# Layer 0 feed-forward: the row normalisation and scaling on ScalarE, the row measurement elsewhere in VectorE's tile

**Profile.** One profiled execution on the slowest core, in us unless ns is written; L12 is line 12 of the kernel. 1 busy time (PEld: TensorE's weight loads), 2 busy tenths in 40 slices (PEclk: granted clock), 3 DMA queues, 4 the chain that ended last, 5 costly groups with the idle time before them and its releaser, 6 DMA issues. The chain is left out here.

```text
span 1614.1 us, 29377 instructions
## 1 busy us (share of the span) xinstructions
PE 1359.5 (84%) x7991; PEld 848.7 (53%) x7992; DVE 1073.3 (66%) x2437; ACT 777.6 (48%) x2322; POOL 635.6 (39%) x660
## 2 busy tenths in 40 slices
PE   4889995767679878899988999988995999978993
PEld 2555552445544344576555566554663666654662
DVE  5898987788658856322655888875334888864224
ACT  3667762444430035332106888843441888833331
POOL 3113422877667523473002111113444665214661
PEclk9999998898979959899997999988998999988997
DMA  4230003300010022497401000231442110411224
GB/s 156 73 110 23 22 9 101 112 0 0 1 52 0 1 84 76 130 304 239 125 10 45 25 22 22 98 124 35 135 127 76 60 52 26 173 56 56 85 84 163
DMA packets 96447, 124.80 MB, mean 77 GB/s; under 512 B 11117, under 2 KB 76464, under 8 KB 96112
## 3 DMA queue, kind: packets, MB, share of 16 engines
q1 hardware_dynamic: 85760, 95.80, 18.4%
q0 software_dynamic: 10608, 28.07, 5.9%
HBM read 91.31 MB, written 33.43 MB: 77 GB/s over the span
## 5 line engine op out<-in xcount | busy, mean ns | idle before, releaser
L702 ACT ACTIVATE l0a_prob<-l0a_ps_s,l0a_neg_max 128x128 f32<-128x128 f32 x512 | 137.6, 398 | 69.3 <-DVE l0a_neg_max L549 63.7
L702 ACT ACTIVATE l2a_prob<-l2a_ps_s,l2a_neg_max 128x128 f32<-128x128 f32 x512 | 138.3, 401 | 26.8 <-DVE l2a_neg_max L549 22.0
L1143 ACT ACTIVATE l3a_prob<-l3a_ps_s,l3a_neg_max 128x256 f32<-128x256 f32 x256 | 104.3, 481 | 34.3 <-DVE l3a_neg_max L1057 32.5
L208 POOL TENSOR_TENSOR ln_rstd<-ln_var_eps,minus_half 128x4 f32<-128x4 f32 (+1 forms) x14 | 23.1, 1659 | 243.0 <-POOLq L172 208.3
L549 DVE TENSOR_REDUCE l2a_neg_max<-l2a_ps_s 128x4 f32<-128x512 f32 x128 | 85.6, 683 | 20.0 <-PE l2a_ps_s L800 19.1
L489 POOL TENSOR_TENSOR l2a_k_head<-l2a_kT,head_of_row 128x512 f32<-128x512 f32 x32 | 33.1, 1055 | 159.3 <-DMA l2a_kT<-k_rows 159.3
L558 DVE COPY l0a_probT<-l0a_ps_t 128x512 f32<-128x512 f32 x128 | 84.6, 682 | 15.4 <-PE l0a_ps_t L812 15.2
L1057 DVE TENSOR_REDUCE l3a_neg_max<-l3a_ps_s 128x2 f32<-128x512 f32 x128 | 84.1, 680 | 13.9 <-PE l3a_ps_s L1194 12.7
L549 DVE TENSOR_REDUCE l0a_neg_max<-l0a_ps_s 128x4 f32<-128x512 f32 x128 | 85.3, 682 | 8.3 <-PE l0a_ps_s L800 7.5
L1765 PE MATMUL l1a_ps_y<-l1a_kv,l1a_tap 128*128 128x512 f32 x192 | 85.4, 608 | 3.7 <-POOL l1a_kv L1737 3.7
L489 POOL TENSOR_TENSOR l0a_k_head<-l0a_kT,head_of_row 128x512 f32<-128x512 f32 x32 | 32.6, 1039 | 137.1 <-DMA l0a_kT<-k_rows 137.1
(11 more groups left out here) (474 smaller groups left out, 3545.4 us busy)
## 6 DMA issues: line engine op xcount, KB each, us to landing
l1f_w_gu<-in_l1f_w_gu SPq DMA_DIRECT2D x32, 352.0 KB, 5.8
expert_results<-zeros SPq DMA_DIRECT2D x1, 8320.0 KB, 26.3
l1f_got<-expert_results SPq DMA_DIRECT2D x16, 512.0 KB, 4.4
expert_results<-l2f_y_sb SPq DMA_DIRECT2D x47, 128.0 KB, 1.7
l1f_w_d<-in_l1f_w_d SPq DMA_DIRECT2D x32, 176.0 KB
l2f_w_gu_all<-in_l2f_w_gu SPq DMA_DIRECT2D x1, 4096.0 KB, 14.3
l3f_w_gu_all<-in_l3f_w_gu SPq DMA_DIRECT2D x1, 4096.0 KB, 15.6
l3f_got<-expert_results SPq DMA_DIRECT2D x16, 256.0 KB, 5.5
```

The source lines that it names most:

```text
L702: last = act.activation(prob[4 * c + j][:, r * P:r * P + P], ps_s[j][:, r * P:r * P + P], ACT.Exp, bias=neg_max[:, j, r:r + 1])
L1143: last = act.activation(prob[4 * c + j][:, m * D:m * D + D], ps_s[j][:, m * D:m * D + D], ACT.Exp, bias=neg_max[:, j, m:m + 1])
```

**Old kernel.**

| what | before |
|---|---|
| median of 3 runs (lowest to highest) | 1614.89 us (1614.23 to 1620.14) |
| profiled execution: time / span | 1616.17 / 1614.1 us |
| mean granted TensorE clock | 0.931 |
| TensorE matmul busy | 1359.5 us (84%) |
| VectorE busy | 1073.3 us (66%) |
| ScalarE busy | 777.6 us (48%) |
| GpSimd busy | 635.6 us (39%) |

**Computes.**

```python
def act_quant(x, bits=8):
    qb = float(2 ** (bits - 1))
    scale = qb / jnp.clip(jnp.max(jnp.abs(x), axis=-1, keepdims=True), 1e-5)
    xq = jnp.clip(jnp.round(x * scale), -qb, qb - 1) / scale
    return x + jax.lax.stop_gradient(xq - x)
...
def bitlinear(x, w):
    return jnp.einsum('bsh,oh->bso', act_quant(x), weight_quant(w))
def h_bitlinear(x, w):            # fwht: normalised Walsh-Hadamard transform of a row
    return jnp.einsum('bsh,oh->bso', act_quant(fwht(x)), weight_quant(w))
...
gate = bitlinear(x, w_gate)       # 256 -> 1024
up = bitlinear(x, w_up)           # 256 -> 1024
return h_bitlinear(jax.nn.silu(gate) * up, w_down)   # 1024 -> 256
...
x = x + _L0_ffn_ref(_layernorm(x, axis=-1), L0_ffn_w_gate, L0_ffn_w_up, L0_ffn_w_down)
```

**Patch.** The normalisation of a row of x becomes a ScalarE activation, with scale `rstd` and a bias `shift` = -mean * rstd that VectorE prepares for several tiles at once. The multiplication by the reciprocal of the row's maximum and the addition of the rounding constant become a second ScalarE activation. VectorE keeps two pieces: `clip_x`, at the beginning of its step, for tile t + 3, and `measure_x` (maximum, reciprocal, dequantisation factors), for tile t + 4, after `scale_h` and ahead of `add_to_x`. ScalarE's step ends with `round_x` for tile t + 4 and `norm` for tile t + 5, behind `round_h`. The normalised row and its maximum get two buffers. VectorE and ScalarE leave the last six steps outside their loop instead of four. TensorE's and GpSimd's lists are as before.

```diff
...
+def over_x_pipe(eng, body):
+
+    body(0, 0)
+    body(1, 1)
+    with eng.Fori(1, B // 2 - 3) as i:
+        body(i * 2, 0)
+        body(i * 2 + 1, 1)
+    for t in range(B - 6, B):
         body(t, t % 2)
...
-        xn = sb("xn", [P, D])
+        xn = [sb(f"xn{u}", [P, D]) for u in range(2)]
+        xr = sb("xr", [P, D])
+        shift = sb("shift", [P, B])
         xq = sb("xq", [P, D], BF16)
         xqT = [sb(f"xqT{u}", [P, KC, P], BF16) for u in range(2)]
-        a_max, a_rec = sb("a_max", [P, 1]), sb("a_rec", [P, 1])
+        a_max, a_rec = [sb(f"a_max{u}", [P, 1]) for u in range(2)], sb("a_rec", [P, 1])
         deq = [sb(f"deq{u}", [P, 2]) for u in range(2)]
         b_max, b_rec = sb("b_max", [P, 1]), sb("b_rec", [P, 1])
         b_deq = [sb(f"b_deq{u}", [P, 1]) for u in range(2)]
...
              "const_done", "xq_done", "deq_done", "xqT_put",
              "xqT_done", "gate_put", "up_put", "silu_done", "prod_done", "mixed_done", "mixT_put", "mixT_done",
              "had_put", "b_scale", "round_done", "hq_done", "hqT_put", "hqT_done", "y_put", "x_done"))
-        rstd_done = sem("rstd_done")
+        rstd_done, shift_done, normed, x_scaled, x_rounded = (sem(n) for n in (
+            "rstd_done", "shift_done", "normed", "x_scaled", "x_rounded"))
         zeroed = sem("zeroed")
         block = st.enter_context(nc.Block())
 
...
 
         @block.vector
         def _(dve):
-            def quantise_x(t, u):
-                dve.drain()
-                normalise(dve, core, xn[:, :], t)
-                dve.drain()
-                dve.tensor_reduce(a_max[:, :], xn[:, :], AX.X, ALU.max, apply_absolute_value=True)
-                dve.drain()
-                dve.tensor_scalar(a_max[:, :], a_max[:, :], 1e-5, 1.0 / 128, ALU.max, ALU.mult)
-                dve.drain()
-                dve.reciprocal(a_rec[:, :], a_max[:, :])
-                if after(t, 2):
-                    dve.wait_ge(silu_done, t - 1)
-                dve.tensor_scalar(deq[u][:, :], w_mean[:, 0:2], a_max[:, :], None, ALU.mult)\
+            def shifts(lo, hi):
+                dve.scalar_tensor_tensor(out=shift[:, lo:hi], in0=core.stats[:, lo:hi, 0], scalar=-1.0, in1=core.rstd[:, lo:hi],
+                                         op0=ALU.mult, op1=ALU.mult).then_inc(shift_done, 1)
+
+            def measure_x(t, u):
+                dve.wait_ge(normed, t + 1)
+                dve.tensor_reduce(a_max[u][:, :], xn[u][:, :], AX.X, ALU.max, apply_absolute_value=True)
+                dve.drain()
+                dve.tensor_scalar(a_max[u][:, :], a_max[u][:, :], 1e-5, 1.0 / 128, ALU.max, ALU.mult)
+                dve.drain()
+                dve.reciprocal(a_rec[:, :], a_max[u][:, :]).then_inc(x_scaled, 1)
+                dve.tensor_scalar(deq[u][:, :], w_mean[:, 0:2], a_max[u][:, :], None, ALU.mult)\
                    .then_inc(deq_done, 1)
-                dve.drain()
-                dve.tensor_scalar(xn[:, :], xn[:, :], a_rec[:, :], MAGIC, ALU.mult, ALU.add)
-                dve.drain()
+
+            def clip_x(t):
+                dve.wait_ge(x_rounded, t + 1)
                 if after(t, 1):
                     dve.wait_ge(xqT_put, t)
-                dve.tensor_scalar(xq[:, :], xn[:, :], MAGIC, 127.0, ALU.subtract, ALU.min).then_inc(xq_done, 1)
+                dve.tensor_scalar(xq[:, :], xr[:, :], MAGIC, 127.0, ALU.subtract, ALU.min).then_inc(xq_done, 1)
 
             def gate_times_up(t, u):
                 dve.wait_ge(silu_done, t + 1)
...
 
             def tile(t, u):
                 if ahead(t, 3):
-                    quantise_x(t + 3, 1 - u)
+                    clip_x(t + 3)
                 if ahead(t, 2):
                     gate_times_up(t + 2, u)
                 scale_h(t, u)
+                if ahead(t, 4):
+                    measure_x(t + 4, u)
                 if after(t, 1):
                     add_to_x(t - 1, 1 - u)
                 quantise_h(t)
 
             dve.wait_ge(rstd_done, 1)
-            quantise_x(0, 0)
-            quantise_x(1, 1)
+            shifts(0, FIRST)
+            measure_x(0, 0)
+            clip_x(0)
+            dve.wait_ge(rstd_done, 2)
+            shifts(FIRST, B)
+            measure_x(1, 1)
+            clip_x(1)
             gate_times_up(0, 0)
-            quantise_x(2, 0)
+            measure_x(2, 0)
+            clip_x(2)
             gate_times_up(1, 1)
-            dve.wait_ge(rstd_done, 2)
-            over_long_pipe(dve, tile)
+            measure_x(3, 1)
+            over_x_pipe(dve, tile)
             finish_rows(dve, core, 0, B - 1)
             add_to_x(B - 1, 1)
             finish_rows(dve, core, B - 1, B)
 
         @block.scalar
         def _(act):
+            def norm(t, u):
+                act.activation(xn[u][:, :], core.xt(t), ACT.Identity, bias=shift[:, bass.ds(t, 1)],
+                               scale=core.rstd[:, bass.ds(t, 1)]).then_inc(normed, 1)
+
+            def round_x(t, u):
+                act.wait_ge(x_scaled, t + 1)
+                if after(t, 1):
+                    act.wait_ge(xq_done, t)
+                act.activation(xr[:, :], xn[u][:, :], ACT.Identity, bias=magic[:, :], scale=a_rec[:, :])\
+                    .then_inc(x_rounded, 1)
+
             def copy_xqT(t, u):
                 act.wait_ge(xqT_put, t + 1)
                 if after(t, 2):
...
                 if ahead(t, 3):
                     copy_xqT(t + 3, 1 - u)
                 round_h(t)
-
+                if ahead(t, 4):
+                    round_x(t + 4, u)
+                if ahead(t, 5):
+                    norm(t + 5, 1 - u)
+
+            act.wait_ge(shift_done, 1)
+            norm(0, 0)
+            norm(1, 1)
             act.wait_ge(const_done, 1)
+            round_x(0, 0)
+            round_x(1, 1)
             copy_xqT(0, 0)
+            norm(2, 0)
             copy_xqT(1, 1)
             silu(0, 0)
+            round_x(2, 0)
+            act.wait_ge(shift_done, 2)
+            norm(3, 1)
             copy_xqT(2, 0)
             silu(1, 1)
-            over_long_pipe(act, tile)
+            round_x(3, 1)
+            norm(4, 0)
+            over_x_pipe(act, tile)
             copy_hqT(B - 1, 0)
             copy_hqT(B - 1, 1)
 
```

More of the change, by code:

```diff
@@ L58, in over_long_pipe @@
     for t in range(n - 4, n):
+        body(t, t % 2)
+def over_x_pipe(eng, body):
[5 more added lines that the diff above has]
+    for t in range(B - 6, B):
         body(t, t % 2)
```

**Outcome.** Run time went down by 1.6%.

The changed kernel takes 1591.85 us (median of 4 runs, 1589.4 to 1599.57), the kernel before, run beside it, 1616.35 us (4 runs, 1614.23 to 1620.14). The ratio is 0.9844, with a 95% interval of 0.981 to 0.9877: faster by 24.5 us by the medians and 25 us by the ratio, 20 to 31 us by its interval.

A forecast was written before the change was run, and what follows sets the result against it. VectorE was taken to set the layer 0 feed-forward's pace; 10.08 us a tile less 2.8 backlog plus 1.1 for ScalarE gave 8.4, taken as 8.8. Saving 15 us, giving back 0.5, predicted 1600 us, range 1591 to 1609.

The forecast's parts named there:

- VectorE's backlog: Layer 0 feed-forward: VectorE's other work delays the maximum after the Hadamard matmuls, about 2.8 us of each 10.08 us tile.
- the measuring filling VectorE's wait for the rounding: VectorE's step, layer 0 feed-forward: measuring x is put into the gap where VectorE waits for ScalarE's rounding; no separate size.
- 15 us in the tiles: Layer 0 feed-forward, some 12 full tiles: 1.27 us saved in each, 15 us.
- 0.5 us given back: Start of the layer 0 feed-forward stage: more crossings between engines cost about 0.5 us.
- the loop without backlog: Layer 0 feed-forward, rounding to rounding: 10.08 us less the 2.8 us backlog, giving 7.3 us per tile.
- two ScalarE passes: Between the rounding and the next copy: two added passes, about 1.1 us together, bringing the loop to 8.4 us.
- The 0.4 us added for closeness: Layer 0 feed-forward tile: 8.8 us taken as an estimate instead of 8.4 us, because three engines are close.
- a floor of 7.9 to 8.4 us: GpSimd's work per tile as second floor: 7.9 us, perhaps 8.4 us once the clip no longer falls into its idle time.
- The rival: New ScalarE passes wait for VectorE, delaying the next copy 3.9 us: tile 11.2 us, kernel 1628 us; slower chance 0.05.

**Why the prediction was right, and where its sizes were off.**

**The cause was right.** The prediction held that VectorE's backlog, 2.8 us per tile between the end of the Hadamard matmuls and the maximum over their result, sets the tile, and that the change removes it. That is the main cause of the 24.5 us (1616.35 to 1591.85): the maximum now starts 0.04 us after the matmuls, not 2.81 us, and 21.67 of the 24.46 us that the trace shows gained in the stage lie in the distances from rounding to rounding, 10.04 us before and 8.28 us now. With the order alone changed and both passes kept on VectorE, 2.1 us of the backlog stayed, a tile took 9.54 us and the kernel 0.9952 of before. With both passes on ScalarE and the measurement taken at the beginning of the step, a tile took 8.28 us, as in the changed kernel. So the gain is that of moving two passes from VectorE to ScalarE. The prediction also counted on the measuring filling VectorE's wait for the rounding; with the passes on ScalarE that place adds nothing that the runs show (with both passes left on VectorE the new order took 6.8 us off the first 12 distances, of 22.0).

**That the time fell inside the range is in part luck.** The forecast was 14.5 us off (15 us in the tiles, 0.5 us given back), and 24.5 us came off. The 1591.85 us lie 0.85 us above the range's lower end of 1591 us, and the interval of the ratio, 0.981 to 0.9877 of 1616.35 us or about 1586 to 1596 us, reaches below it. Of the 10 us between forecast and trace, 7.0 us lie in the first 12 distances (21.97 us shorter, not 15 us) and 3.7 us in the start of the stage; the last three distances (0.3 us longer) and the end of the stage (0.42 us longer) take 0.7 us back.

**The loop was right to 0.1 us, and was then not trusted.** The prediction worked out 7.3 us for the loop without backlog, added about 1.1 us for two ScalarE passes, came to 8.4 us, and then took 8.8 us because three engines were close. The profiles hold both terms. In the last tiles no x is left to quantise; there the kernel before has its roundings 7.30 us apart (and 7.31 us at the next; start us, duration us, engine, line, output<-inputs):

```profile
425.61 1.20 ACT L1450 ACTIVATE l0f_rounded<-l0f_ps_f,l0f_magic,l0f_b_rec 128x1024 f32<-128x1024 f32 x1 [1.03 <-DVE l0f_b_rec L1388]
...
432.91 1.20 ACT L1450 ACTIVATE l0f_rounded<-l0f_ps_f,l0f_magic,l0f_b_rec 128x1024 f32<-128x1024 f32 x1 [1.03 <-DVE l0f_b_rec L1388]
```

and the changed kernel walks through all the stages of the sum at its end:

```profile
379.37 1.20 ACT L1483 ACTIVATE l0f_rounded<-l0f_ps_f,l0f_magic,l0f_b_rec 128x1024 f32<-128x1024 f32 x1 [0.27 <-DVE l0f_b_rec L1402]
...
387.65 1.20 ACT L1483 ACTIVATE l0f_rounded<-l0f_ps_f,l0f_magic,l0f_b_rec 128x1024 f32<-128x1024 f32 x1 [0.27 <-DVE l0f_b_rec L1402]
388.76 0.59 ACT L1457 ACTIVATE l0f_xr<-l0f_xn,l0f_magic,l0f_a_rec 128x256 f32<-128x256 f32 x1
389.25 0.58 ACT L1477 ACTIVATE l0f_mixedT<-l0f_ps_t 128x512 f32<-128x512 f32 x1
...
395.45 1.21 ACT L1483 ACTIVATE l0f_rounded<-l0f_ps_f,l0f_magic,l0f_b_rec 128x1024 f32<-128x1024 f32 x1 [0.20 <-DVE l0f_b_rec L1402]
...
403.11 1.20 ACT L1483 ACTIVATE l0f_rounded<-l0f_ps_f,l0f_magic,l0f_b_rec 128x1024 f32<-128x1024 f32 x1 [1.03 <-DVE l0f_b_rec L1402]
...
410.42 1.21 ACT L1483 ACTIVATE l0f_rounded<-l0f_ps_f,l0f_magic,l0f_b_rec 128x1024 f32<-128x1024 f32 x1 [1.03 <-DVE l0f_b_rec L1402]
```

8.28 us with two passes behind the rounding (379.37 to 387.65), 7.80 us with one (387.65 to 395.45, the copy directly behind `l0f_xr`), 7.31 us with none (403.11 to 410.42, and 7.31 us again at the next; in the step between, of 7.66 us, ScalarE's first copy still waits 0.25 us for TensorE's turn). A pass costs 0.49 us, not the 0.594 us that the prediction read from a like pass in the next stage, because the next begins before it has ended. So 7.30 + 2 x 0.49 = 8.28 us. The 0.4 us added for closeness was the term that was mis-sized: the runs show none of it. GpSimd, for which the prediction had a floor of 7.9 to 8.4 us, took 8.17 us per tile, and neither waited nor was waited for in the steady tiles. With its last operation cut to a quarter of its columns the distance stayed 8.28 us, and with the same cut and the normalisation moved to where ScalarE waited for TensorE it fell to 7.79 us. In 12 tiles the step from 8.8 to 8.28 us is 6.2 us.

**The start of the stage was forecast with the wrong sign.** The prediction gave back 0.5 us for more crossings between engines; the start, from the last row statistics of the stage ahead to the first rounding, became 3.2 us shorter (31.92 to 28.71 us). The crossings do cost 0.24 us: the first gate product came 11.54 us after the last row statistics before, and 11.78 us after. But the quantisation of the third tile stands between the first and the second tile's gate products as well. From the start of the first gate product to the end of that clip VectorE needed 6.72 us before (276.43 to 283.15) and needs 4.00 us now (279.06 to 283.06); the kernel before first, then the changed one:

```profile
276.43 1.28 DVE L1377 SCALAR_TENSOR_TENSOR l0f_prod<-l0f_ps_u,l0f_deq,l0f_gate 128x1024 f32<-128x1024 f32 x1 [3.99 <-PE l0f_ps_u L1501]
...
281.96 1.19 DVE L1370 TENSOR_SCALAR l0f_xq<-l0f_xn 128x256 bf16<-128x256 f32 x1
```

```profile
279.06 1.28 DVE L1391 SCALAR_TENSOR_TENSOR l0f_prod<-l0f_ps_u,l0f_deq,l0f_gate 128x1024 f32<-128x1024 f32 x1 [4.00 <-PE l0f_ps_u L1549]
...
281.81 1.25 DVE L1384 TENSOR_SCALAR l0f_xq<-l0f_xr 128x256 bf16<-128x256 f32 x1
```

These 2.72 us are most of the 3.2 us. With the order alone changed the start took 31.92 us, as before; with ScalarE's passes and the measurement at the beginning of the step, 29.13 us. It is the same relief, in a place that the prediction looked at only for its cost.

**The rival.** The prediction's way to slower, at 1628 us, needed each ScalarE pass to wait for VectorE in its place and hold up the next tile's copy. In the changed kernel they follow the rounding at 1.11 and 1.60 us without idle time.

**What to carry to other kernels.**

Write down the loop through the buffer that exists once, link by link, and see which engine's backlog holds up one of its links; work taken off that engine is worth the backlog, less what the loop gains in links elsewhere. The last steps of a pipeline, where part of the work is missing, measure such a loop in the trace without an experiment. An engine that is nearly always busy beside the loop (here 8.17 of 8.28 us) cost nothing here, and no allowance was to be added for it; it is the next limit, once the loop is shorter than its work.

**What was not expected of the hardware.**

Two ScalarE passes of 128x256 in a row last 0.59 us each and start 0.49 us apart: 0.10 us of each lies under the next. The Trainium skill's page "ScalarE: Activation LUTs", section "What ACT_TABLE_LOAD costs", states that back-to-back activations overlap by about 93 ns; the trace agrees.

The clip of x, a 128x256 pass, took 0.294 us before, when GpSimd was waiting for VectorE at that moment, and takes 1.352 us (medians) now, beside a GpSimd operation. In the kernel before, too, it took 1.19 us in the three tiles in which GpSimd was at work (at 281.96, 292.66 and 303.38 us). The GpSimd operation beside it lasts 1.72 us, where the others of a tile last about 1.27 us, but that is no price of the move: the same operation lasted 1.72 us in the kernel before, where it started while VectorE wrote `l0f_hq` (359.33 to 360.84), as it does now (348.34 to 349.34).

```profile
360.25 1.72 POOL L1345 TENSOR_TENSOR l0f_prod<-l0f_fly 128x512 f32<-128x512 f32 x1
```

The longer clip did not lengthen the tile, since VectorE still sat idle 0.78 us behind it, until the silu was done. The Trainium skill's page "SBUF — State Buffer", section "Who interferes with whom", describes the port pair that VectorE and GpSimd share as an exclusive lock, for which the second one waits; the stretched clip agrees with it in kind.
